# Sampling a deformable convolution tap by tap, with a ring of three taps between sampling and product

## The diff under test

The 36 sets of a tile go tap by tap: a tap's four groups are two successive pairs. `sampled` keeps three taps of 512 pixels in place of two whole tiles. After the turn of every second pair TensorE multiplies the tap before, both channel halves at once (four matmul calls, eight records in the profile); the ninth tap of a tile is multiplied in the second pair of the next tile. A semaphore `taken` counts multiplied taps: filing a tap waits for the tap three before it, and the copy of a tile out of PSUM waits for its nine taps. The copy and the statistics of a tile are done one tile later, not two. The last lines of each engine follow from that.

```diff
--- before.py
+++ after.py
@@ -433,7 +433,7 @@
     NPAIR = GATHERS // 2
     RING = 12
     MIX = 3
-    KC = TAPS * HALVES
+    KEPT = 3
     idx_v = idx_all[:, :, :, :, :, :].rearrange("p b r j q t -> p (b r j) (q t)")
     wts_v = wts_all[:, :, :, :, :, :, :].rearrange("p b r j q t s -> p (b r j) (q t s)")
     conv_v = conv.rearrange("(m p) n -> p m n", p=P)
@@ -451,7 +451,7 @@
         weights = sb("weights", [P, TAPS, HALVES, C])
         rows = sb("rows", [P, RING, ROW])
         mixed_sb = sb("mixed_sb", [P, 2 * MIX, C])
-        sampled = sb("sampled", [P, 2, KC, CHUNK])
+        sampled = sb("sampled", [P, KEPT, HALVES, CHUNK])
         conv_sb = sb("conv_sb", [P, 2, HALVES, CHUNK])
         idx = sb("idx", [P, 2, GATHERS], I32)
         wts = sb("wts", [P, 2, GATHERS * CORNERS])
@@ -473,7 +473,7 @@
         mixed = sem("mixed")
         turned = sem("pair_turned")
         filed = sem("filed")
-        conv_ready = sem("conv_ready")
+        taken = sem("taken")
         conv_kept = sem("conv_kept")
         counted = sem("counted")
         conv_out = [sem(f"conv_out{i}") for i in range(2)]
@@ -483,8 +483,7 @@
 
         def slot_of(g):
 
-            pair, side = g // 2, g % 2
-            return 2 * (pair // TAPS) + side, pair % TAPS
+            return g % PXT, g // PXT
 
         def tiles(eng, step):
 
@@ -538,7 +537,7 @@
             def conv_copy(par, n):
 
 
-                act.wait_ge(conv_ready, n + 1)
+                act.wait_ge(taken, (n + 1) * TAPS)
                 if not isinstance(n, int) or n >= 2:
                     act.wait_ge(conv_out[par], (n // 2) * 16 if isinstance(n, int) else upto(n >> 1, TILES) * 16)
                 act.activation(conv_sb[:, par, :, :].rearrange("p m n -> p (m n)"),
@@ -549,10 +548,10 @@
 
                 def file(n):
                     act.wait_ge(turned, s * NPAIR + n + 1)
-                    half, t = n // TAPS, n % TAPS
-                    if n == 0 and (not isinstance(s, int) or s >= 2):
-                        act.wait_ge(conv_ready, s - 1)
-                    act.activation(sampled[:, par, 2 * t:2 * t + 2, half * 256:half * 256 + 256],
+                    t, half = n // 2, n % 2
+                    if half == 0:
+                        at_least(act, taken, s * TAPS + t - KEPT + 1)
+                    act.activation(sampled[:, t % KEPT, :, half * 256:half * 256 + 256],
                                    ps_turn[:, n % MIX, :].rearrange("p (h n) -> p h n", h=HALVES),
                                    ACT.Copy).then_inc(filed, 1)
 
@@ -568,13 +567,12 @@
                                        scale=wts[:, par, at:at + 1]).then_inc(scaled, 1)
                     if n >= 2:
                         file(n - 2)
-                    if n == 4 and (not isinstance(s, int) or s >= 2):
-                        conv_copy(par, s - 2)
+                    if n == 6 and (not isinstance(s, int) or s >= 1):
+                        conv_copy(1 - par, s - 1)
                 file(NPAIR - 2)
                 file(NPAIR - 1)
 
             tiles(act, step)
-            conv_copy(0, TILES - 2)
             conv_copy(1, TILES - 1)
 
         @block.vector
@@ -616,11 +614,10 @@
 
                         load_indices(upto((s + 1) & (TILES - 1), TILES - 1) if not isinstance(s, int) else s + 1,
                                      1 - par)
-                    if n == 6 and (not isinstance(s, int) or s >= 2):
-                        count(s - 2, par, s - 2 if isinstance(s, int) else upto(s - 2, TILES - 1))
+                    if n == 9 and (not isinstance(s, int) or s >= 1):
+                        count(s - 1, 1 - par, s - 1 if isinstance(s, int) else upto(s - 1, TILES - 1))
 
             tiles(dve, step)
-            count(TILES - 2, 0, TILES - 2)
             count(TILES - 1, 1, TILES - 1)
             dve.wait_ge(counted, TILES)
             for m in range(HALVES):
@@ -641,17 +638,17 @@
         def _(pe):
             pe.wait_ge(weights_in, 16 * (TAPS + 2))
 
-            def product(s, par, kc):
-
-                t, h = kc // HALVES, kc % HALVES
-                pe.wait_ge(filed, s * NPAIR + TAPS + t + 1)
-                if kc == 0 and (not isinstance(s, int) or s >= 2):
+            def product(s, par, t):
+
+                pe.wait_ge(filed, s * NPAIR + 2 * t + 2)
+                if t == 0 and (not isinstance(s, int) or s >= 2):
                     pe.wait_ge(conv_kept, s - 1)
-                for m in range(HALVES):
-                    last = pe.matmul(ps_conv[:, par, m, :], weights[:, t, h, m * P:(m + 1) * P],
-                                     sampled[:, par, kc, :], start=(kc == 0), stop=(kc == KC - 1))
-                if kc == KC - 1:
-                    last.then_inc(conv_ready, 1)
+                for h in range(HALVES):
+                    for m in range(HALVES):
+                        last = pe.matmul(ps_conv[:, par, m, :], weights[:, t, h, m * P:(m + 1) * P],
+                                         sampled[:, t % KEPT, h, :], start=(t == 0 and h == 0),
+                                         stop=(t == TAPS - 1 and h == HALVES - 1))
+                last.then_inc(taken, 1)
 
             def step(s, par, k):
                 for n in range(NPAIR):
@@ -666,12 +663,14 @@
                                              mixed_sb[:, g % (2 * MIX), h * P:(h + 1) * P],
                                              ident[:, :], is_transpose=True, start=True, stop=True)
                     last.then_inc(turned, 1)
-                    if not isinstance(s, int) or s >= 1:
-                        product(s - 1, 1 - par, n)
+                    if n % 2 == 1:
+                        if n >= 3:
+                            product(s, par, n // 2 - 1)
+                        elif not isinstance(s, int) or s >= 1:
+                            product(s - 1, 1 - par, TAPS - 1)
 
             tiles(pe, step)
-            for kc in range(KC):
-                product(TILES - 1, 1, kc)
+            product(TILES - 1, 1, TAPS - 1)
 
 
 def token_stage(nc, x, conv, d, out, keep):
```

## What the kernel has to compute

```python
off = _conv3x3(x, w_off, b_off).reshape(B, K, 2, H, W)
...
py = hh[None, None] + ky[None, :, None, None] + off_y
px = ww[None, None] + kx[None, :, None, None] + off_x
sampled = _bilinear_gather(x, py, px)
wk = w_conv.reshape(CHO, C, K)
out = jnp.einsum('bckhw,ock->bohw', sampled, wk)
mu = out.mean(axis=(0, 2, 3))
var = out.var(axis=(0, 2, 3))
inv = gamma / jnp.sqrt(var + BN_EPS)
out = out * inv[None, :, None, None] + (beta - mu * inv)[None, :, None, None]
```

## Where the time went without the edit

| what | value |
| --- | --- |
| three runs | 4576.14, 4579.32, 4621.39 us (median 4579.32) |
| profiled execution, its span | 4597.7 us |
| busy PE, DVE, ACT, POOL | 3339.9, 2963.0, 1799.7, 2345.3 us |
| gathers of `conv_stage` | first issued at 400.3 us, last at 2185.8 us |
| last matmul of `conv_stage` | starts at 2228.6 us |
| bytes moved | 1029.11 MB |

### Its profile

One profiled execution on the slowest core, in us unless ns is written; L12 is line 12 of the kernel. 1 busy time (PEld: TensorE's weight loads), 2 busy tenths in 40 slices (PEclk: granted clock), 3 DMA queues, 4 the chain that ended last, 5 costly groups with the idle time before them and its releaser, 6 DMA issues. The chain is left out here.

```text
span 4597.7 us, 75299 instructions
## 1 busy us (share of the span) xinstructions
PE 3339.9 (73%) x18810; PEld 2125.0 (46%) x18811; DVE 2963.0 (64%) x7455; ACT 1799.7 (39%) x3469; POOL 2345.3 (51%) x1985
## 2 busy tenths in 40 slices
PE   2644777878888878887677759886888868884661
PEld 1211333333333333333355547664776656674540
DVE  2333888878888878787367756665677657773222
ACT  0111444544544444454132225443544434442220
POOL 1103888788887788778223432334344344443224
PEclk7866899989989989999877779998999979997985
DMA  9997999999999989999311224443555445554664
GB/s 234 257 201 230 349 345 354 362 342 348 355 348 357 357 339 349 344 358 341 115 37 46 68 73 125 128 128 120 162 166 166 138 147 166 164 165 151 202 184 132
DMA packets 508708, 1029.11 MB, mean 224 GB/s; under 512 B 78948, under 2 KB 324132, under 8 KB 507196
## 3 DMA queue, kind: packets, MB, share of 16 engines
q0 software_dynamic: 192000, 675.39, 39.4%
q1 hardware_dynamic: 316348, 349.89, 26.5%
HBM read 827.89 MB, written 197.20 MB: 223 GB/s over the span
## 5 line engine op out<-in xcount | busy, mean ns | idle before, releaser
L608 DVE SCALAR_TENSOR_TENSOR mixed_sb<-rows,wts,mixed_sb 128x256 f32<-128x256 f32 x3456 | 1410.9, 478 | 346.6 <-ACT mixed_sb L567 281.1
L528 POOL DMA_INDIRECT rows<-table,idx x1152 | 1423.8, 1236 | 363.4 <-issue 253.7
L651 PE MATMUL ps_conv<-sampled,weights 128*128 128x512 f32 x2304 | 1155.3, 628 | 0.0
L567 ACT ACTIVATE mixed_sb<-rows,wts 128x256 f32<-128x256 f32 x1152 | 569.2, 507 | 762.1 <-DMA rows<-table,idx 759.5
L665 PE MATMUL ps_turn<-ident,mixed_sb 128*128 128x128 f32 x2304 | 402.4, 302 | 406.3 <-DVE mixed_sb L608 363.6
L665 PEld LDWEIGHTS ps_turn<-ident,mixed_sb 128*128 128x128 f32 x2304 | 280.1, 152 | 847.8 <-issue 716.1
L651 PEld LDWEIGHTS ps_conv<-sampled,weights 128*128 128x128 f32 x2304 | 420.5, 203 | 309.2 <-issue 309.2
L1127 POOL TENSOR_TENSOR ln_rs<-ln_var,c_power 128x4 f32<-128x4 f32 x65 | 66.9, 1029 | 860.0 <-DVE ln_var L1457 859.7
L1167 POOL DMA_INDIRECT got<-results,cidx x256 | 251.3, 982 | 400.5 <-DVE cidx L1608 235.2
L1340 DVE TENSOR_TENSOR ys<-py,b 128x256 f32<-128x256 f32 x288 | 121.7, 423 | 504.3 <-PE py L1699 392.8
L555 ACT ACTIVATE sampled<-ps_turn 128x512 f32<-128x512 f32 x576 | 332.3, 582 | 172.2 <-PE ps_turn L665 172.0
(11 more groups left out here) (194 smaller groups left out, 4397.4 us busy)
## 6 DMA issues: line engine op xcount, KB each, us to landing
w<-in_w SPq DMA_DIRECT2D x288, 256.0 KB
table<-tok SPq DMA_DIRECT2D x128, 512.0 KB, 10.4
xs<-slots SPq DMA_DIRECT2D x288, 128.0 KB
results<-ys SPq DMA_DIRECT2D x288, 128.0 KB, 2.9
rows<-table,idx POOLq DMA_INDIRECT x1152, 6.4
raw<-in_x SPq DMA_DIRECT2D x8, 2048.0 KB, 17.5
conv_raw<-conv_sb SPq DMA_DIRECT2D x32, 512.0 KB, 3.2
firsts<-first SPq DMA_DIRECT2D x32, 512.0 KB, 2.8
```

The source lines that it names most:

```text
L528: pool.indirect_dma_start(rows[:, g % RING, :], None, table, bass.IndirectOffsetOnAxis(idx[:, par, q * TAPS + t:q * TAPS + t + 1], 0))\
L567: act.activation(mixed_sb[:, g % (2 * MIX), :], rows[:, g % RING, 0:C], ACT.Copy, scale=wts[:, par, at:at + 1]).then_inc(scaled, 1)
L608: ins = dve.scalar_tensor_tensor(mixed_sb[:, g % (2 * MIX), :], rows[:, g % RING, corner * C:(corner + 1) * C], wts[:, par, at:at + 1], mi ...
L651: last = pe.matmul(ps_conv[:, par, m, :], weights[:, t, h, m * P:(m + 1) * P], sampled[:, par, kc, :], start=(kc == 0), stop=(kc == KC - 1))
```

## Timing with the edit

Run time went up by 3.7%.

The change made the kernel slower: 4766.70 us (4755.82 to 4785.32) against 4598.16 us for the kernel before over all its runs up to then (4576.14 to 4621.39). The ratio is 1.0366, with a 95% interval of 1.0308 to 1.0424. A ratio here compares the fast executions of both kernels, so it is not always the quotient of the two medians.

What follows compares the result with a forecast made beforehand. The prediction took the convolution stage to be held by its gathers and VectorE together. From 4579.3 us it took 25.8 us for the last tile's product, giving 4553.5, and predicted 4554 us, between 4532 and 4584.

Steps and rivals of the forecast that it cites:

- I expect nothing from the middle of the stage: Convolution loop before the last tile: same gathers, mixes, turns and matmuls, so no change in time.
- TensorE's longer product: Every second pair: eight records hold TensorE 3.44 us, next turn up to 1.5 us late, covered by the 7.7 us ring.
- The end of the stage: Last tile, after the last mix: 16 product records remain instead of 76, removing about 25.8 us.
- products at the lower clock: TensorE after waits for rows: eight records take 6.1 us, adding 64 us, about 4618 us; slower by over 1%: 0.10.
- The sum: Whole kernel: 4579.3 us before, less 25.8 us at the stage's end, gives 4553.5 us.

Runs made afterwards that it cites:

- all eight kernels: The kernel before, the changed kernel and six follow-up variants of these two, one profile each; their gather loops took 1785.6 to 2031.7 us.

## Looking back

### Why the prediction was wrong

**Main cause: the statistics of a tile moved from VectorE's pair 6 to its pair 9, and there a run of mixes followed them in which a gather of GpSimd was held for about 9 us, in nearly every tile.** The changed kernel took 1.0366 of the time before (1.0308 to 1.0424). With its statistics and the copy ahead of them put back to their old places, and the tap order kept, it took 0.9997 (0.9968 to 1.0027). The old kernel with those two places moved late took 1.0526. With the copy alone put back the ratio was 1.0259, so the statistics' place is the larger part; the copy's is about 1%, and how it acts stays open. (A mix is one instruction of VectorE that adds a gathered corner; six make a pair, and a tile has 18 pairs. A run is a stretch of mixes with no pause over 0.15 us. A place is the number of a gather among the 36 of its tile, from 0.) The steps:

- **"I expect nothing from the middle of the stage" failed.** The prediction compared counts of work there (same gathers, mixes, turns and matmuls) and asked only what TensorE's longer product does. It never asked what two moved operations do to the engines in step. That term, put at nothing, was the miss: the loop from first to last gather became 185.7 us longer, 182.4 us of it in the gather issues.
- **How the loss arises.** In step, six mixes come every 2.57 us with a pause of about 0.09 us ahead of them, and gathers are issued every 1.3 us or so. The two statistics instructions take 1.28 us. VectorE is then late, has rows waiting, and runs 25 mixes in 9.97 us without a pause. A gather issued in that run ended 0.80 us after it, 9.19 us long instead of 0.94; the DMA engines fell from 401 to 226 GB/s, and VectorE then waited 4.71 us for rows. Throughout the loop GpSimd starts a gather 0.30 us after the one before it has ended, so the time of a hold is lost: moving the statistics alone back to pair 6, with the copy already back, took the loop from 1936.8 to 1815.3 us, which is about 4 us a tile for operations of 1.28 us. A single wait put into the run ended the hold 0.81 us after the gap opened, and the hold came back in the next run without a gap.
- **What the Trainium skill says of it.** The Trainium skill, "SBUF — State Buffer", section "Who interferes with whom", says that a VectorE instruction with two SBUF inputs contends with a GpSimd instruction that reads SBUF, and that whoever comes second blocks. The mixes here have two SBUF inputs and the gathers read their indices from SBUF, so the runs agree as far as the blocking goes. The Trainium skill speaks there of a hold for one whole instruction; in these traces it lasted through most of a run of 25, 9.97 us, and the measurement decides. That a port is the thing held is the Trainium skill's word: the runs show who holds whom, and when it ends, but not through what.
- **The old place was not free either.** In the kernel before, the statistics stood some 17 us into a run in 13 of 30 tiles, and a run of 24 or more mixes followed them in 8 of 30; at the later place it followed in 27 of 31. At places 20 to 25 of the old order 16 gathers were over 2 us, 51 us together; at places 26 to 30 of the new kernel 28 were, 240 us together.
- **The end of the stage was right.** The prediction priced the last tile's product at 60 records of 0.43 us, 25.8 us off the path. The end of the stage went from 51.6 to 26.1 us. With both places back and each product cut in two the kernel took 0.9950 of the time before (0.9929 to 0.9971), which is 4606.21 x 0.005 = 23 us; in its profile the end gave 26.6 us and the loop took back 14.1.
- **TensorE's longer product, thought harmless, was a small term.** With the places back, whole products gave 0.9997 and halved ones 0.9950: about 0.5%. The other way round, with the places late, halving the products made the kernel slower (1.0480 against 1.0366). The sign depends on the rest, and no run settled how; in the profiles the loop changed by what the gather issues did (15.6 and 18.0 us less, 60.4 and 60.9 us more), so it acts through the held gathers. The strongest way to a slower kernel that the prediction named was products at the lower clock, 64 us. With whole products kept and the two places back, the ratio was 0.9997, and the loop was 29.7 us longer than before, not 64.
- **The range and the chances.** The range of 4532 to 4584 us left room for noise and for nothing in the loop, and slower by over 1% got 0.10. The sum also stood on 4579.3 us, the median of three; over all runs up to the result the median was 4598.16. The trace of before already had a warning: 56 gathers of over 2 us at places 10 to 19, 271 us together. A gather issue of 5.17 us beside a median of 0.941 was there to be asked about. GpSimd's idle time before the gathers, 363.4 us, held another hint: it is almost all the 0.30 us between one gather and the next, so GpSimd had no slack to absorb a hold.

### What to carry to other kernels

Where GpSimd issues the gathers and VectorE consumes them, look at the longest gather issues and not at their mean, and lay them beside VectorE's runs without a gap. A short VectorE operation put in where both are in step can cost several times its length, as 1.28 us cost about 4 us here, so try more than one place for it, and hold such places fixed when something else in the loop is changed. An end-of-stage saving can be read off the last rows; whether the loop lets it through must be read from the loop.

### What the runs showed of the hardware

- A gather issued on GpSimd during a long run of VectorE's mixes can be held until the mixes pause. Of the 54 gathers of over 4 us in the kernel after (from 600 us on), 53 ended 0.81 to 0.82 us after the last mix before a pause. In 38 cases this was the end of a run, in 4 a pause of about 0.14 us that the timeline joins over, and in 11 another VectorE operation followed that mix: the two index copies in 10, the statistics in one. One, at 699.57 us, was let go inside a run; why stays open. Over all eight kernels 367 of 389 such gathers ended 0.79 to 0.83 us after the last mix before a pause or another operation. Here is a gather let go at the index copies:

```profile
913.81 6.81 DVE L606 SCALAR_TENSOR_TENSOR mixed_sb<-rows,wts,mixed_sb 128x256 f32<-128x256 f32 x17
920.54 0.17 DVE L581 COPY idx<-idx_all 128x36 int32 x1
920.63 0.23 DVE L582 COPY wts<-wts_all 128x144 f32 x1
920.78 2.46 DVE L606 SCALAR_TENSOR_TENSOR mixed_sb<-rows,wts,mixed_sb 128x256 f32<-128x256 f32 x6
```

```profile
916.26 5.17 POOL L527 DMA_INDIRECT rows<-table,idx  x1 [0.76 <-DVE mixed_sb L606]
```

- The hold is not tied to a single instruction: the one of 9.19 us lay across some 23 mixes, and with a gap of 1.22 us it shrank from about 9 us to 1.67 us. What makes a hold begin is not shown: the gather ahead of the one of 9.19 us was issued in the same run and took 1.22 us.
- In the stretch before that hold the gathers moved 401 GB/s at a DMA share of 1.00, and 226 GB/s at 0.57 during it. The DMA engines were full there, and GpSimd issued with only its 0.30 us between gathers; which of the two would limit the loop if nothing were held is not shown.
